# A fused two-layer perceiver kernel: another end of the first attention, and another order of work in the layers behind it

## The edit

In `part_one`: the last batch's exponentials are added by VectorE and no longer by GpSimd, behind the layernorm of group 0, which VectorE does ahead of them; TensorE turns the normalised rows at score tile 12 of the last batch. The sum of a weight over its 16 heads is made in the batch before, as four halving additions. The joined weights are made on TensorE between the last denominator and the projection. The separate block is gone, and the first weights of the second half are loaded during the last batch.

In `part_two`: the key products of the context for group r = 0 are made in the feed-forward part of r = 1 ahead, those for r = 1 at the end of the cross attention of r = 0; its value products come behind the first two score tiles. The exponentials of the self attention are signalled, turned and copied by pairs of tiles in two banks. The experts use six banks in turn, with VectorE's gates first and the other group's layernorm behind tile 0.

```diff
@@ part_one, ScalarE @@
+            def first_cols():
+                for c in range(2):
+                    act.wait_ge(first.cols_ready, c + 1)
+                    act.activation(first.y_t[:, c, :], m_bank[0][:, GTOK * c:GTOK * c + GTOK], ACT.Copy).then_inc(first.cols_copied, 1)
...
             hold(B - 1)
+            for s in range(2):
+                act.wait_ge(joined, 2 * s + 1)
+                act.activation(first.att_vo[s][:, :, :].rearrange("p k d -> p (k d)"), m_bank[1 - s][:, 0:2 * D], ACT.Copy).then_inc(joined_copied, 1)
@@ part_one, GpSimd @@
                             key_lows(b + 2, j)
+                        if not exists(b + 1):
+                            continue
@@ part_one, VectorE @@
+            def sum_heads():
+
+                wo1 = own["wo1"]
+                dve.wait_ge(own_in, 16 * len(OWN))
+                for n, heads in enumerate((8, 4, 2)):
+                    dve.tensor_tensor(wo1[:, 0:heads, :], wo1[:, 0:heads, :], wo1[:, heads:2 * heads, :], ALU.add).then_inc(heads_summed, 1)
+                    dve.wait_ge(heads_summed, n + 1)
+                dve.tensor_tensor(own["wo1_sum"][:, :], wo1[:, 0, :], wo1[:, 1, :], ALU.add).then_inc(heads_summed, 1)
+
+            def last_batch(b, j):
+
+                layernorm_rows(dve, Steps(dve, first.ln_steps), [x_res[:, t, :] for t in range(GT)], [first.y[:, t, :] for t in range(GT)],
+                               first.stats, first.mv, first.half_var, first.root, first.work).then_inc(first.rows_ready, 1)
+                for k in range(1, ADDS + 1):
+                    dve.wait_ge(exp_done, UNITS * b + 2 * k + 2)
+                    if k == 1:
+                        dve.wait_ge(sum_ready, b - 1)
+                        before = probs[0]
+                    else:
+                        before = sums[j]
+                    dve.wait_ge(sum_added, ADDS * b + k - 1)
+                    dve.tensor_tensor(sums[j][0:rows(k), :, :], before[0:rows(k), :, :], probs[k % RING][0:rows(k), :, :], ALU.add).then_inc(sum_added, 1)
+                    if 2 * k + 2 == SUMS_U[j]:
+                        invert(b - 1)
+                        normalise(b - 1, 1 - j)
...
             walk(dve, step)
-            dve.wait_ge(own_in, 16 * len(OWN))
-            dve.tensor_reduce(own["wo1_sum"][:, :], own["wo1"][:, :, :].rearrange("p h d -> p d h"), AX.X, ALU.add).then_inc(heads_summed, 1)
             invert(B - 1)
             normalise(B - 1, 1)
+            for s, bo in enumerate((own["bo0"], own["bo1"])):
+                dve.wait_ge(joined, 2 * s + 2)
+                dve.tensor_tensor(first.att_row[s][:, :], m_bank[1 - s][:, 2 * D:3 * D], bo[:, :], ALU.add).then_inc(rows_made, 1)
             add_out(NT - 1)
@@ part_one, TensorE @@
+                        if not exists(n) and u == FIRST_U:
+                            turn_first()
+
+            def turn_first():
+                pe.wait_ge(max_taken, QT * 2 * B)
+                pe.wait_ge(first.rows_ready, 1)
+                for c in range(2):
+                    for t in range(GT):
+                        last = pe.transpose(m_bank[0][:, GTOK * c + P * t:GTOK * c + P * t + P], first.y[:, t, P * c:P * c + P], ident[:, :])
+                    last.then_inc(first.cols_ready, 1)
+
+            def join_values():
+
+                pe.wait_ge(own_in, 16 * len(OWN))
+                for c in range(2):
+                    for k in range(2):
+                        last = pe.matmul(m_bank[1][:, D * c:D * c + D], own["wv0"][:, k, P * c:P * c + P], own["wo0"][:, k, :], start=(k == 0), stop=(k == 1))
+                last.then_inc(joined, 1)
...
             add_keys(B - 1, 1)
+            join_values()
             project(NT - 1)
@@ part_two @@
+EXPERT_BANKS = (3, 4, 5, 6, 2, 7)
...
-        fold_values(nc, bank, own, att_vo, att_row, load_weights, normalise_first)
@@ part_two, ScalarE: self attention @@
-                    last.then_inc(att_exp, 1)
-                    act.wait_ge(att_turned, n + 1)
-                    act.activation(att_pt[:, :], bank[1][:, :], ACT.Copy).then_inc(att_turned_copied, 1)
+                        if t % 2:
+                            last.then_inc(att_exp, 1)
+                    for h in range(2):
+                        two = slice(2 * P * h, 2 * P * h + 2 * P)
+                        act.wait_ge(att_turned, 2 * n + h + 1)
+                        act.activation(att_pt[:, two], bank[1 - h][:, two], ACT.Copy).then_inc(att_turned_copied, 1)
@@ part_two, ScalarE: keys and values of the context @@
+                def copy_keys(g, banks):
+                    for c in range(2):
+                        act.wait_ge(xk_ready, 2 * g + c + 1)
+                        act.activation(xk[:, c, :, :].rearrange("p b s -> p (b s)"), bank[banks[c]][:, :], ACT.Copy).then_inc(xk_copied, 1)
...
+                    place_values(0)
                     for n in range(SM + 2):
...
+                        if n < 3:
+                            place_values(n + 1)
+                    if r == 0:
+                        copy_keys(g + 1, XOUT_BANKS)
@@ part_two, VectorE: experts @@
                     g = 2 * i + r
-                    normalise_other(4, r)
...
                             dve.wait_ge(gate_bias_added, g + 1)
+                            normalise_other(4, r)
@@ part_two, TensorE: self attention @@
-                    pe.wait_ge(att_exp, n + 1)
                     for t in range(GT):
-                        last = pe.transpose(bank[1][:, tile(t)], att_p[:, t, :], ident[:, :])
-                    last.then_inc(att_turned, 1)
-                    pe.wait_ge(att_turned_copied, n + 1)
+                        if t % 2 == 0:
+                            pe.wait_ge(att_exp, 2 * n + t // 2 + 1)
+                        last = pe.transpose(bank[1 - t // 2][:, tile(t)], att_p[:, t, :], ident[:, :])
+                        if t % 2:
+                            last.then_inc(att_turned, 1)
@@ part_two, TensorE: feed-forward and cross attention @@
+                def keys_of_context(g, banks):
+
+                    pe.wait_ge(first_in, 16 * g + 16)
+                    if banks is XOUT_BANKS:
+                        pe.wait_ge(pair_v_done, 4 * g)
+                    for c in range(2):
+                        pe.matmul(bank[banks[c]][:, :], x_wk[:, P * c:P * c + P], ctx_first[:, :, 0, :], start=True, stop=True).then_inc(xk_ready, 1)
...
                     banks_free(1, r)
+                    if r == 1:
+                        wait_in(pe, "cross_in")
+                        keys_of_context(2 * i, XS_BANKS)
...
+                        if n == 1:
+                            values_of_context()
+                        if n == SM and r == 0:
+                            keys_of_context(g + 1, XOUT_BANKS)
@@ part_two, TensorE: experts @@
+                    def expert_pair(m):
+
+                        t, e2 = divmod(m, NE // 2)
+                        if m >= len(EXPERT_BANKS):
+                            pe.wait_ge(expert_added, GT * NE * g + 2 * (m - len(EXPERT_BANKS)) + 2)
+                        for k in range(2):
+                            last = pe.matmul(bank[EXPERT_BANKS[m % len(EXPERT_BANKS)]][:, :], yt[:, k, tile(t)],
+                                             experts[:, k, 2 * e2:2 * e2 + 2, :].rearrange("p e d -> p (e d)"), start=(k == 0), stop=(k == 1))
+                        last.then_inc(expert_ready, 1)
+
+                    for m in range(GT * NE // 2):
+                        expert_pair(m)
+                        if m == NE // 2 - 1:
                             pe.wait_ge(gate_steps, GATE_STEPS * g + GATE_STEPS)
...
+                        if m == NE // 2:
                             pe.wait_ge(gate_copied, g + 1)
```

More of the change, by code:

```diff
@@ L59, in rows @@
     return P if t < FULL_T else TAIL
+FIRST_U = 12
 class Steps:
@@ L101, in layernorm_rows, with __init__, sb, sem @@
     return last
-def part_one(nc, a, x_res, ident, own, own_in):
+class First:
+    def __init__(self, nc, ctx):
+        def sb(name, shape):
+            return ctx.enter_context(nc.sbuf_tensor(name, shape, F32))
+        def sem(name):
+            return ctx.enter_context(nc.semaphore(name))
+        self.att_w = sb("att0_w", [P, 2, 4, P])
+        self.att_b = sb("att0_b", [P, 4])
+        self.block_mask = sb("block_mask", [P, P])
+        self.att_vo = [sb(f"att{s}_vo", [P, 2, D]) for s in range(2)]
+        self.att_row = [sb(f"att{s}_row", [P, D]) for s in range(2)]
+        self.y = sb("y2_0", [P, GT, D])
+        self.y_t = sb("y_t0", [P, 2, GTOK])
+        self.stats = sb("stats2", [P, GT, 6])
+        self.mv = sb("mv2", [P, GT, 2])
+        self.half_var = sb("half_var2", [P, GT])
+        self.root = sb("root2", [P, GT])
+        self.work = sb("work2", [P, GT])
+        self.ln_steps = sem("ln2_steps")
+        self.rows_ready = sem("rows2_ready")
+        self.cols_ready = sem("cols2_ready")
+        self.cols_copied = sem("cols2_copied")
```

(77 more changed lines are left out.)

89 lines of the change are left out of this document (26 added, 63 removed).

## The program it belongs to

```python
# x (32, 64, 256), ctx_512 (32, 1601, 64)
x = x + L0_xattn(layernorm(x), ctx_512)  # 16 heads, rope on the keys, softmax over 1601
x = x + L0_attn(layernorm(x))            # one head of 256, softmax over the 64 tokens
x = x + L0_ffn(layernorm(x))             # h = gelu(x W1) in 16 blocks of 64, the 4 best by a router kept, then W2
x = x + L1_xattn(layernorm(x), ctx_512)  # 16 heads of 16, keys and values from context rows 0..63, causal
x = x + L1_attn(layernorm(x))            # 16 query heads that are equal, so that Wo is summed over heads
x = x + L1_ffn(layernorm(x)):
    logits = x @ Wr                       # 8 experts
    w, sel = top_k(logits, 2); w = softmax(w)
    out += gate[..., e] * (x @ We[e] + be[e])   # for each e
```

## The kernel as it stood

| | before |
|---|---|
| median of 3 runs (lowest to highest) | 1844.35 us (1842.7 to 1846.18) |
| profiled execution: its own time / its span | 1843.79 us / 1842.0 us |
| granted TensorE clock, mean | 0.968 of full speed |
| TensorE busy (instructions) | 1706.0 us, 93% (8386) |
| GpSimd busy | 1120.0 us, 61% (494) |
| VectorE busy | 1088.6 us, 59% (1744) |
| ScalarE busy | 739.3 us, 40% (1357) |
| DMA, mean over the span | 42 GB/s |

### One profiled run, no edit

The page is one execution under the profiler, slowest core; times in us unless marked ns, Lnnn a source line. Parts: engine busy times, 40 slices in busy tenths (PEclk is TensorE's granted clock), DMA queues, the critical chain, the costliest instruction groups (busy, mean ns, idle before and its releaser), DMA issues. The chain is left out here.

```text
span 1842.0 us, 25775 instructions
## 1 busy us (share of the span) xinstructions
PE 1706.0 (93%) x8386; PEld 750.7 (41%) x8386; DVE 1088.6 (59%) x1744; ACT 739.3 (40%) x1357; POOL 1120.0 (61%) x494
## 2 busy tenths in 40 slices
PE   8479999999999999999999999977998899998888
PEld 7322332332333333323323323325654644565544
DVE  4355675676576576576566666535445666545565
ACT  1235545454554555455455455432223301314310
POOL 0178999999999999999999999862002201001200
PEclk9679999999999999999999999988998999999999
DMA  7311111211111111121121110004001000001000
GB/s 245 116 35 54 51 34 38 64 34 34 56 43 37 50 50 37 37 62 37 34 65 37 34 57 29 23 0 160 1 12 24 1 12 12 1 1 20 11 1 23
DMA packets 56219, 76.87 MB, mean 42 GB/s; under 512 B 19818, under 2 KB 43506, under 8 KB 55108
## 3 DMA queue, kind: packets, MB, share of 16 engines
q1 hardware_dynamic: 56164, 76.15, 14.1%
HBM read 34.89 MB, written 2.10 MB: 20 GB/s over the span
## 5 line engine op out<-in xcount | busy, mean ns | idle before, releaser
L308 POOL TENSOR_TENSOR sums<-sums,probs 128x1024 f32<-128x1024 f32 (+1 forms) x352 | 872.3, 2478 | 33.7 <-ACT probs L367 6.9
L412 DVE TENSOR_REDUCE maxes<-m_bank 128x1 f32<-128x801 f32 (+1 forms) x512 | 482.3, 983 | 388.8 <-PE m_bank L509 388.0
L367 ACT ACTIVATE probs<-s_bank 128x512 f32<-128x512 f32 (+1 forms) x832 | 474.5, 599 | 448.5 <-PE s_bank L530 435.0
L541 PE MATMUL v_bank<-probs,kv 128*64 128x512 f32 (+1 forms) x1664 | 408.8, 609 | 0.0
L527 PE MATMUL s_bank<-q_both,k_both 128*128 128x512 f16 (+1 forms) x832 | 324.3, 390 | 16.7 <-ACT probs L367 13.4
L530 PE MATMUL s_bank<-q_shift,k_one 65*128 65x512 f16 (+1 forms) x832 | 318.2, 382 | 1.6 <-DMA q_shift<-shift_row 1.6
L527 PEld LDWEIGHTS s_bank<-q_both,k_both 128*128 128x128 f16 (+1 forms) x832 | 81.0, 97 | 351.6 <-ACT probs L367 209.1
L1044 POOL TENSOR_TENSOR xs<-xs,xmax 128x512 f32<-128x512 f32 x32 | 33.4, 1042 | 296.1 <-DVE xmax L1251 296.1
L541 PEld LDWEIGHTS v_bank<-probs,kv 128*64 128x64 f32 (+1 forms) x1664 | 100.0, 136 | 204.8 <-issue 154.4
L509 PE MATMUL m_bank<-k_one,q_max 64*128 64x512 f16 (+2 forms) x512 | 134.0, 343 | 22.0 <-DVE maxes L412 20.4
L509 PE MATMUL m_bank<-k_both,q_max 64*128 64x512 f16 (+2 forms) x512 | 134.1, 343 | 0.0
(11 more groups left out here) (155 smaller groups left out, 1900.2 us busy)
## 6 DMA issues: line engine op xcount, KB each, us to landing
kv<-kv_next SPq DMA_DIRECT2D x32, 416.0 KB, 2.9
raw<-in_ctx SPq DMA_DIRECT2D x32, 384.0 KB
q_both<-q_hi SPq DMA_DIRECT2D x128, 64.0 KB, 2.1
wo<-in_wo SPq DMA_DIRECT2D x2, 2048.0 KB, 12.7
q_max<-q_hi SPq DMA_DIRECT2D x32, 128.0 KB, 2.4
k_one<-k_both SPq DMA_DIRECT2D x32, 128.0 KB, 2.2
q_shift<-q_lo SPq DMA_DIRECT2D x64, 64.0 KB, 2.0
k_one<-k_both SPq DMA_DIRECT2D x32, 72.1 KB, 1.9
```

The lines of the kernel that those rows point to most:

```text
L308: pool.tensor_tensor(sums[j][0:rows(k), :, :], before[0:rows(k), :, :], probs[k % RING][0:rows(k), :, :], ALU.add).then_inc(sum_added, 1)
L367: act.activation(probs[k % RING][0:n_rows, half, :], s_bank[u % 2][0:n_rows, :], ACT.Exp).then_inc(exp_done, 1)
L412: dve.tensor_reduce(maxes[:, g, part:part + 1], m_bank[r][:, 0:end - first], AX.X, ALU.max).then_inc(max_taken, 1)
L541: last = pe.matmul(v_bank[DC * half:DC * half + DC, :], kv[j][0:rows(t), t, :], probs[t % RING][0:rows(t), half, :], start=(t == 0), stop= ...
```

## Timing with the edit

New time over old: 0.9678, so faster.

| | before | after |
|---|---|---|
| median (lowest to highest), 4 runs each | 1845.13 us (1842.7 to 1846.18) | 1787.05 us (1779.24 to 1788.23) |
| ratio, 95% interval | | 0.9678 (0.9649 to 0.9708) |
| profiled execution: its own time / its span | 1843.79 / 1842.0 us | 1788.23 / 1786.5 us |
| granted TensorE clock, mean | 0.968 | 0.981 |
| TensorE busy (8386 instructions in both) | 1706.0 us | 1687.6 us |

The kernel is 58 us faster by the medians, 55.5 us by the two spans. TensorE runs the same 8386 instructions in 18.4 us less busy time, so about a third of the 55.5 us is the same work at a higher clock, and the other 37 us are TensorE's idle time.

What follows compares the result with a forecast made beforehand. TensorE was taken to set the pace or wait on one named chain where the change acts. The terms 21 + 12 + 8 + 7 = 48 us gave 1796 us, range 1783 to 1812 us.

Steps and rivals of the forecast that it cites:

- The experts: Second half's expert parts: gates first removes 7 of the 7.2 us of waits; six banks let TensorE run ahead.
- The end of the first attention: End of first half: 4.5 us GpSimd wait goes, second half starts 19 us earlier, faster first products add 2; 21 us.
- The keys: Second half's cross attention: 15.3 us of key waits go, about 3 of 3.8 us kept per block; 12 us.
- Self attention by pairs: Second half's self attention: tile pairs halve the exponentials wait and shorten the copy, about 1 us in each of eight; 8 us.
- The other side, near 1850 us: VectorE's queue holds up the last batch and layernorm makes TensorE wait for banks in four groups; chance of slower 0.02.

## Looking back

### Why the prediction was right, and which of its terms were not

It said 1796 us, 48 us less; measured were 1787.05 us, 58 us less. The time lies in the stated range, and each of its four mechanisms was there, but two terms were too small, one of them by far, and one too large, and these errors partly cancelled (+12 and +4 us against -7 us). That the total was only 9 to 10 us off is in part luck.

The main cause of the measured time is that TensorE, which sets the pace, was rid of most of its waits at four places, and of slow clock that followed them. Idle time of TensorE fell by 37 us, and the busy time for the same 8386 instructions by 18.4 us (1706.0 to 1687.6). By place, from the two traces: the end of the first attention 13.8 us, self attention 7.9 us, context keys with the feed-forward part ahead of them 16.3 us, experts 18.9 us, less 1.4 us for a later first score. The last three were each put back in a run of their own. For the first, no run puts back GpSimd's additions or the separate block; it rests on the two traces.

- **The experts, predicted 7 us, measured 18.9 us in the traces.** This is the term that was furthest off. The prediction counted the 7.2 us for which TensorE waited for the gates. It left out 2.7 us of waits for the turned gates, which went too, and above all what follows a wait, 9.1 us of busy time in the four groups: with the old expert part the first two groups ran at a granted clock of 0.91 and 0.92, and the same products took 7.1 us more busy time beside 6.9 us of idle time; after the change the groups are filled (32.70 of 32.70 us) at 1.00. With only the layernorm put back ahead of the gates, one wait of 3.9 us cost 10 us, since the clock fell to 0.84, while one of 1.7 us cost 1.8 us. In the kernel before, one of 1.7 us with another of 0.7 us close behind cost 5.8 us. Put back alone, the layernorm order cost 10 us by the measured times and 13.6 us in the trace, four banks in place of six 17 us and 14.7 us, and both together 12.5 us and 19 us; the times are known to some 6 to 8 us. So neither is the gain by itself: gates first alone only moves TensorE's wait from the gates (7.2 us) to the banks that the layernorm leaves unread (9.0 us).
- **The end of the first attention, predicted 21 us, measured 13.8 us (and 0.8 us in the self attention behind it).** Of the 21 us, 19 were to come from the path between the last products of the first half and the first of the second, and 2 from a faster clock in these. That path shrank by 21.2 us, the first products by 2.8 us, and the denominator came without a wait for GpSimd. What the prediction did not look at is the sum of the weight over its heads, moved into the batch before the last. There GpSimd adds exponentials, and the four additions took 11.2 us and not 4.6 us; the maxima behind them came late, and TensorE waited 7.5 us. With these additions put into the last batch, where GpSimd is idle, the kernel took 1777.8 us, 8 us less.
- **The keys, predicted 12 us, measured 16.3 us.** With the old order of the cross attention put back the kernel took 20 us more (17 us by the medians), and 16.9 us in the stretch itself. The wait of 15 us went to 1.8 us. The prediction took off 3.3 us, since layernorm and masks would hold up the first exponential and the keys would lengthen a full stretch. It left out the clock here too: in the first round the two cross attentions had 0.96 and 0.91 before and 1.00 after. Of the 16.3 us, 3.2 us are less busy time for the same products and 13.1 us are less idle time. The same code differed by up to 5 us in this stretch from trace to trace, so neither the 16.3 nor the 16.9 us is known better than that.
- **Self attention by pairs, predicted 8 us, measured 7.9 us from before to after, and 12 us when it alone was put back.** Its waits account for 8.4 us of the 12, and the slower clock for the rest, 3.7 us more busy time. That 8 and 7.9 agree is partly luck: 2.8 of the 7.9 us are the first products', which the prediction had put under the end of the first attention. The first two groups won just 0.8 us in all, since VectorE's layernorm of the next group, which stands ahead of the masks, ran beside GpSimd's zeroing and addition, and its masks came late. TensorE waited 2.4 us for the first exponentials there, and 0.9 us before:

```profile
1247.62 6.99 POOL L1151 MEMSET wide_k<- 128x4096 f32 x2 [39.26 <-POOLq L136]
...
1251.20 3.44 DVE L94 TENSOR_SCALAR root<-work 128x4 int32<-128x4 int32 x1
...
1254.68 2.29 DVE L95 TENSOR_SCALAR root<-root 128x4 int32<-128x4 int32 x1
```

These are rows of the changed kernel's timeline; the same two instructions take 0.17 us each where GpSimd is idle. The kernel before had this conflict too:

```profile
1259.81 4.81 DVE L91 TENSOR_SCALAR half_var<-mv 128x4 f32<-128x4 f32 x1
...
1264.66 2.27 DVE L93 TENSOR_SCALAR root<-work 128x4 int32<-128x4 int32 x1
```

But there the layernorm began 2.5 us ahead of the group's first products, which took 9.9 us, and was done before the masks were due. Now it begins together with products that take 7.1 us.

- **The other side, near 1850 us**, for which VectorE would have held up the last batch and TensorE waited for banks, had one true part. VectorE did hold up TensorE, but in the batch before, by 7.5 us. In the last batch its additions took 1.2 us each and kept up, and with six banks no wait for a bank is left.

The Trainium skill has the conflict, in "SBUF — State Buffer", section "Who interferes with whom": VectorE and GpSimd share one pair of ports as an exclusive lock, which a VectorE instruction needs if it has two inputs in SBUF while GpSimd's instruction reads SBUF, or if it runs in a 2-port mode, and the loser waits for the other's whole instruction. The traces here agree: an addition of 256 columns took 2.45 us beside GpSimd's additions and 0.42 us without, and a shift of four columns 2.36 us against 0.17 us, ending when GpSimd's addition did; the maxima, read from PSUM, took 0.98 us on average although GpSimd was adding beside them. The lock itself isn't visible in a trace.

### What to carry to other kernels

Price a wait of the engine that sets the pace by its stretch and not by its row: look at the granted clock and the busy time of the same products behind it, since here a wait of 3.9 us cost 10 us, one of 1.7 us cost 1.8 us, and one of 1.7 us with 0.7 us more close behind cost 5.8 us. Before moving small VectorE work on SBUF data into a free gap, look at what GpSimd does there; the same four additions cost 4.6 us beside an idle GpSimd and 11.2 us beside a busy one. When work is put ahead of other work on a helper engine, give its consumer the buffers to run past it, or the wait only changes its name.

### What the runs showed of the hardware

- The length of a wait alone did not say what the clock did behind it. In the variants, a wait of TensorE of 3.9 us was followed by a granted clock of 0.84 over the group, each of three waits of 3.0 us by 0.95, and a single one of 1.7 us by 1.00. In the kernel before, 3.9 us and 0.7 us more close behind gave 0.92, and 1.7 us and 0.7 us more gave 0.91 in one group and 0.95 in another.
- The two variants of the changed kernel that have the 3.9 us wait spread over 12 and 19 us from run to run. The others stayed within 5 us, but for an odd run some 4 to 8 us faster, and so did the kernel before, though it has that wait too. So the wait by itself does not explain the spread, which stays open.
- The time up to the first score was 98 to 100 us in seven traces and 91.6 us in one, with the same program there as in six of them, so a difference of 8 us between two single executions can come from the start alone.
